# Retention and expert FFN: gate and MLP channel-major, head norm one stage earlier, expert loop one stage longer

## The diff under test

In the retention the gate is projected with the weights stationary, so it comes out with channels on the partitions; the head norm is scaled on tokens, transposed first in the next step, given scale and bias per partition by ScalarE on its way out of PSUM, and multiplied by the gate on VectorE. W1 is applied channel-major too, so that GELU writes the operand of W2 directly and four transposes and a copy go. The sum of squares moves from stage 5 to stage 4, and its division by 16 into ScalarE's Square. On TensorE, Wo now follows the query-key projection. In the FFN loop the down projection runs three tiles behind the load in place of two, weights are copied two tiles ahead into a ring of six, and the oscillator tables' angle reduction and the loads of the inverse decays run inside the loop.

```diff
...
                         wait(act, s["ytok_ready"], g + 1)
                         act.activation(yc[:, v].rearrange("p a b -> p (a b)"), b_y[:, 0:256], ACT.Copy) \
                            .then_inc(s["yc_sb"], 1)
+                        wait(act, s["yc_sb"], g + 1)
+                        wait(act, s["var_ready"], g)
+                        act.activation(sq[:], yc[:, v], ACT.Square, scale=DH ** -0.5).then_inc(s["sq_ready"], 1)
+                    if on(5):
+                        g = t - 5
+                        wait(act, s["halved"], 1)
+                        wait(act, s["gyt_ready"], g + 1)
+                        wait(act, s["gy_ready"], g)
+                        act.activation(ynT[:], b_xz[:, 0:256], ACT.Identity,
+                                       scale=gn[:, 0, layer(g):layer(g) + 1],
+                                       bias=gn[:, 1, layer(g):layer(g) + 1]).then_inc(s["ynT_sb"], 1)
...
-                    if on(7):
-                        g = t - 7
-                        wait(act, s["ht_ready"], g + 1)
-                        wait(act, s["w2_ready"], g)
-                        act.activation(hT[:].rearrange("p a b -> p (a b)"), b_t, ACT.Copy) \
-                           .then_inc(s["hT_sb"], 1)
-                    if on(3):
-                        raw_scores(t - 3, 1)
...
-                    if on(5):
-                        g = t - 5
-                        wait(act, s["gyt_ready"], g + 1)
-                        wait(act, s["wo_ready"], g)
-                        act.activation(gyT[:].rearrange("p a b -> p (a b)"), b_xz[:, 0:256], ACT.Copy) \
-                           .then_inc(s["gyT_sb"], 1)
-                    if on(4):
-                        g, v = t - 4, (u - 4) % RING
-                        wait(act, s["yc_sb"], g + 1)
-                        wait(act, s["var_ready"], g)
-                        act.activation(sq[:], yc[:, v], ACT.Square).then_inc(s["sq_ready"], 1)
...
-                        wait(act, s["ht_ready"], g)
-                        act.activation(h[:].rearrange("p a b -> p (a b)"), b_t, ACT.Gelu_apprx_tanh) \
-                           .then_inc(s["h_sb"], 1)
+                        wait(act, s["w2_ready"], g)
+                        act.activation(hT[:].rearrange("p a b -> p (a b)"), b_t, ACT.Gelu_apprx_tanh) \
+                           .then_inc(s["hT_sb"], 1)
...
-                    if on(2):
-                        g, v = t - 2, (u - 2) % RING
-                        wait(pool, s["gate_ready"], g + 1)
-                        wait(pool, s["gy_ready"], g - 3)
-                        for dst, tab in ((gs, gns), (gb, gnb)):
-                            row = spread(tab[:, bass.ds(layer(g), 1), :], 1, 2)
-                            ins = pool.tensor_tensor(dst[:, v], gate[:, v], row, ALU.mult)
-                        ins.then_inc(s["gsb_ready"], 1)
...
@@ -518,6 +500,15 @@
                     w = (u - 3) % RING
                     if isinstance(t, int) and t == 5:
                         pe.wait_ge(s["loaded_w"], 16 * N_W)
+                    if on(5):
+                        g, v = t - 5, (u - 5) % RING
+                        wait(pe, s["xzT_sb"], t)
+                        wait(pe, s["yn_ready"], g + 1)
+                        for c in range(2):
+                            ins = pe.transpose(b_xz[:, c * P:c * P + P], yc[:, v, c], eye)
+                        ins.then_inc(s["gyt_ready"], 1)
+                    if on(3):
+                        scores(t - 3, w, 1)
                     if on(3):
...
-                    if on(7):
-                        if on(2):
-                            wait(pe, s["qkT_sb"], t - 1)
-                        wait(pe, s["h_sb"], t - 6)
-                        for n in range(4):
-                            ins = pe.transpose(b_t[:, n * P:n * P + P],
-                                               h[:, n // 2, (n % 2) * P:(n % 2) * P + P], eye)
-                        ins.then_inc(s["ht_ready"], 1)
                     if on(3):
-                        scores(t - 3, w, 1)
                         outputs(t - 3, w, 0)
...
-                                ins = pe.matmul(b_sum[:, c * P:c * P + P], hT[:, 2 * c + f],
-                                                w2[:, bass.ds(layer(g), 1), f, :], start=(f == 0),
-                                                stop=(f == 1))
+                                ins = pe.matmul(b_sum[:, c * P:c * P + P], hT[:, f, c * P:c * P + P],
+                                                w2[:, layer(g), f, :], start=(f == 0), stop=(f == 1))
                         ins.then_inc(s["w2_ready"], 1)
...
-                    if on(5):
-                        g, v = t - 5, (u - 5) % RING
-                        if hi > lo:
-                            wait(pe, s["xzT_sb"], t + 1)
-                        wait(pe, s["gy_ready"], g + 1)
+
+                    if on(0):
+                        wait(pe, s["xzT_sb"], t + 1)
+                        wait(pe, s["v_centred"], 2 if t >= GROUPS // 2 else 1)
+                        wait(pe, s["gate_ready"], t)
                         for c in range(2):
-                            ins = pe.transpose(b_xz[:, c * P:c * P + P], yc[:, v, c], eye)
-                        ins.then_inc(s["gyt_ready"], 1)
-
-                    def projections(bank, n, done):
+                            pe.matmul(b_vg[:, c * P:c * P + P], xzT[:, c], wqkvg[:, layer(t), 2, :],
+                                      start=True, stop=True)
+                        pe.matmul(b_vg[:, 256:512], wqkvg[:, layer(t), 3, :], xzT[:, 0:2],
+                                  start=True, stop=True).then_inc(s["vg_ready"], 1)
+                    if on(3):
+                        wait(pe, s["yT_sb"], t - 2)
                         for c in range(2):
-                            ins = pe.matmul(bank[:, 256 * c:256 * c + 256], xzT[:, c],
-                                            wqkvg[:, bass.ds(layer(t), 1), 2 * n:2 * n + 2, :],
+                            ins = pe.transpose(b_y[:, c * P:c * P + P], yT[:, c], eye)
+                        ins.then_inc(s["ytok_ready"], 1)
+                    if on(6):
+                        wait(pe, s["qkT_sb"], min(t - 1, STEPS))
+                        wait(pe, s["xzT_sb"], t + 1)
+                        for f in range(2):
+                            ins = pe.matmul(b_t[:, 256 * f:256 * f + 256],
+                                            w1[:, layer(t - 6), f * P:f * P + P], xzT[:, 2:4],
                                             start=True, stop=True)
-                        ins.then_inc(s[done], 1)
-
+                        ins.then_inc(s["w1_ready"], 1)
                     if on(0):
-                        if not on(5):
-                            wait(pe, s["xzT_sb"], t + 1)
-                        if isinstance(t, int):
-                            wait(pe, s["v_centred"], 2 if t >= GROUPS // 2 else 1)
-                        wait(pe, s["gate_ready"], t)
-                        projections(b_vg, 1, "vg_ready")
+                        wait(pe, s["rot_ready"], t)
+                        for c in range(2):
+                            ins = pe.matmul(b_qk[:, 256 * c:256 * c + 256], xzT[:, c],
+                                            wqkvg[:, layer(t), 0:2, :], start=True, stop=True)
+                        ins.then_inc(s["qk_ready"], 1)
                     if on(5):
                         g = t - 5
                         if on(7):
                             wait(pe, s["x_next"], t - 6)
                         elif on(3):
                             wait(pe, s["kv_taken"], 2 * t - 4)
-                        wait(pe, s["gyT_sb"], g + 1)
+                        wait(pe, s["gy_ready"], g + 1)
                         for c in range(2):
                             ins = pe.matmul(b_sum[:, c * P:c * P + P], gyT[:, c],
-                                            wo[:, bass.ds(layer(g), 1), :], start=True, stop=True)
+                                            wo[:, layer(g), :], start=True, stop=True)
                         ins.then_inc(s["wo_ready"], 1)
-                    if on(6):
-                        if on(7):
-                            wait(pe, s["hT_sb"], t - 6)
-                        wait(pe, s["xzT_sb"], t + 1)
-                        for c in range(2):
-                            ins = pe.matmul(b_t[:, 256 * c:256 * c + 256], xzT[:, 2 + c],
-                                            w1[:, bass.ds(layer(t - 6), 1), :], start=True, stop=True)
-                        ins.then_inc(s["w1_ready"], 1)
-                    if on(0):
-                        wait(pe, s["rot_ready"], t)
-                        projections(b_qk, 0, "qk_ready")
-                    if on(3):
-                        wait(pe, s["yT_sb"], t - 2)
-                        for c in range(2):
-                            ins = pe.transpose(b_y[:, c * P:c * P + P], yT[:, c], eye)
```

(213 more changed lines are left out.)

30 lines of the change are left out of this document (8 added, 22 removed).

## The computation

```python
# retention layer i (after a layer norm with ln_scale, ln_bias)
Y = einsum(att * Dm, V)                       # per head
Y = (Y - mean(Y)) * rsqrt(var(Y) + EPS)       # per head of 16 channels
Y = Y.reshape(B, S, D) * gn_s + gn_b
Yr = (swish(x @ Wg) * Y) @ Wo + X
X = gelu(layer_norm(Yr) @ W1[i]) @ W2[i] + Yr
# FFN: shared expert for all tokens, one of 8 routed experts per token
acc + swiglu(where(top_id == e, xs, 0), wg, wu, wd)
# oscillator
state = (v * cos(t * freqs) + v * k_sh) * g
mem = cumsum(state * decay) / (decay + 1e-6)   # decay = gamma ** t
```

## Where the time went without the edit

| quantity | value |
|---|---|
| time, median of 3 | 777.83 us (776.98 to 779.89) |
| profiled execution, own time | 788.07 us |
| its span | 786.3 us |
| busy over the span | PE 589.0, DVE 631.5, ACT 334.9, POOL 324.8 us |
| 220 to 280 us (retention): busy of 60 us | PE 55.65, DVE 58.27, ACT 36.83, POOL 28.15 us; TensorE clock 1.00 |
| one retention step (start of the yT transposes, 252.01 to 263.91 us) | 11.90 us |
| the scalar operation on 128x16 (L779), the two on the gate tables (L825, L831), the four-wide xz (L808), means at 200 to 320 us | 584, 407 and 407, 582 ns |
| the same xz operation at 440 to 560 us, with GpSimd idle beside it | 343 ns |
| transposes of h (L536), four a step | 0.66 us |
| 560 to 580 us (end of the first FFN): busy of 20 us | PE 0.00, DVE 14.56 us; DMA share 0.88 |

### One profiled run, no edit

How to read it: one execution, slowest core, us unless ns; L and a number is a source line. 1 busy time by engine, 2 the same in 40 slices (tenths; PEclk the granted TensorE clock), 3 DMA queues, 4 the chain that set the end, 5 groups by cost and what they waited for, 6 DMA issues and landing times. The chain is left out here.

```text
span 786.3 us, 13139 instructions
## 1 busy us (share of the span) xinstructions
PE 589.0 (75%) x3944; PEld 425.8 (54%) x3944; DVE 631.5 (80%) x1896; ACT 334.9 (43%) x744; POOL 324.8 (41%) x308
## 2 busy tenths in 40 slices
PE   0578789999899999999987768789019842278793
PEld 0344556666666666666654555589015521265793
DVE  5867899999999999999998566746965999855463
ACT  0243556556566566566553212167024401012482
POOL 2334344544544544544541007747111645106473
PEclk9877899999999999999999556989659966559997
DMA  9809000000000000000000020122730000001234
GB/s 312 305 27 137 0 1 3 1 1 3 1 1 1 1 2 2 1 2 1 1 2 1 0 88 17 50 70 82 107 75 0 1 0 0 0 1 38 61 93 133
DMA packets 33492, 31.90 MB, mean 41 GB/s; under 512 B 4352, under 2 KB 30080, under 8 KB 32896
## 3 DMA queue, kind: packets, MB, share of 16 engines
q1 hardware_dynamic: 28464, 23.44, 12.6%
q0 software_dynamic: 2560, 5.26, 1.9%
q10 hardware_dynamic: 2400, 2.36, 0.9%
HBM read 21.32 MB, written 9.74 MB: 39 GB/s over the span
## 5 line engine op out<-in xcount | busy, mean ns | idle before, releaser
L438 POOL TENSOR_TENSOR att<-att,small 128x512 f32<-128x512 f32 x64 | 83.7, 1308 | 176.8 <-ACT att L346 176.8
L491 PE MATMUL banks<-qexp,qkT 64*128 64x512 f32 x256 | 77.0, 680 | 0.0
L579 PE MATMUL banks<-wqkvg,xzT 128*128 128x256 f32 x256 | 72.5, 413 | 2.7 <-ACT xzT L386 2.7
L468 POOL TENSOR_TENSOR qk<-cosq,sinq 128x512 f32<-128x512 f32 x32 | 43.9, 1370 | 58.9 <-DVE sinq L732 58.8
L808 DVE TENSOR_SCALAR xz<-resid,mv,rs 128x128 f32<-128x128 f32 x128 | 66.4, 578 | 1.6 <-DVE rs L174 0.3
L386 ACT ACTIVATE xzT<-banks,lnsb 128x512 f32<-128x512 f32 (+1 forms) x38 | 27.0, 710 | 94.3 <-PE banks L562 94.3
L976 POOL DMA_INDIRECT rows_back<-ffn_yt,ffn_xt x48 | 49.4, 1030 | 38.5 <-DVE ffn_yt L1227 37.9
L562 PE MATMUL banks<-small,xz 128*128 128x128 f32 x128 | 23.3, 300 | 51.3 <-DVE xz L808 51.3
L579 PEld LDWEIGHTS banks<-wqkvg,xzT 128*128 128x128 f32 x256 | 50.6, 209 | 14.6 <-issue 4.5
L367 ACT ACTIVATE qexp<-qkT,small 128x256 f32<-128x256 f32 x128 | 54.6, 497 | 1.0
L1095 PE MATMUL banks<-ffn_xtT,ffn_wt 128*128 128x128 f32 x384 | 54.3, 287 | 0.1
(11 more groups left out here) (232 smaller groups left out, 1488.3 us busy)
## 6 DMA issues: line engine op xcount, KB each, us to landing
rows_in<-zero_rows SPq DMA_DIRECT2D x2, 1548.0 KB, 16.7
ffn_xt<-rows_in SPq DMA_DIRECT2D x48, 64.5 KB, 1.9
rot<-in_rot SPq DMA_DIRECT2D x3, 1024.0 KB, 13.7
routed_sb<-in_routed SPq DMA_DIRECT2D x1, 3072.0 KB, 11.6
rdec_tab<-power_rows SPq DMA_DIRECT2D x16, 128.0 KB, 7.5
ffn_yg<-rows_back SPq DMA_DIRECT2D x8, 256.0 KB, 7.7
rot<-in_rot ACTq DMA_DIRECT2D x1, 1024.0 KB, 13.2
w<-in_W SPq DMA_DIRECT2D x2, 512.0 KB, 7.2
```

What stands on the lines that cost most here:

```text
L438: pool.tensor_tensor(att[:, c, HALF:HEADS], att[:, c, HALF:HEADS], spread(causal.unsqueeze(1), 1, HALF), ALU.mult) \
L468: pool.tensor_tensor(qk[:, v].rearrange("p a b c -> p (a b c)"), cosq[:].rearrange("p a b -> p (a b)"), sinq[:].rearrange("p a b -> p (a b ...
L491: ins = pe.matmul(b_att[:, 4 * hh:4 * hh + 4, :], qkT[rows, v, 1, c], qexp[rows, v % 2, c], start=True, stop=True)
L579: ins = pe.matmul(bank[:, 256 * c:256 * c + 256], xzT[:, c], wqkvg[:, bass.ds(layer(t), 1), 2 * n:2 * n + 2, :], start=True, stop=True)
```

## On the chip

New time over old: 1.094, so slower.

The changed kernel takes 854.7 us (median of 10 runs, 850.8 to 862.5) against 780.4 us (10 runs, 777.0 to 790.0) before: 1.094 times as long, 95% interval 1.089 to 1.099. The profiled execution took 855.7 us, its span 853.5 us.

A forecast was written before the change was run, and what follows sets the result against it. The prediction took a ring through Wo to bound the full retention step, at 12.1 us. From 777.8 us, +6 for some 27 steps, -3 for the drain and -7 for the first FFN gave 774 us, range 752 to 791.

The forecast's parts named there:

- a ring through Wo: Full retention step: xz transposes, Wo, residual add, norm, next xz close a ring of 11.90 us, at most 0.33 us slack.
- the key-value product cost 0.2 us: Full retention step: a later key-value product adds 0.2 us to the estimate of 12.1 us a step.
- VectorE's arc gets 1.2 us shorter: Full retention step: the arc loses 0.5 us of scalar op and, if GpSimd no longer runs beside xz, 0.7.
- TensorE's arc from the xz transposes to the end of Wo grows by 1.4 us: Full retention step: W1, query-key projection and yT transposes ahead of Wo add 1.73 us; with the smaller terms +1.43.
- Only two prices: Full retention step: the sum counts changes of the arcs and lost slack, with no term for TensorE's clock.
- The first FFN saves 7 us: First FFN: decay loads and angle reduction inside the loop save 10 us; a loop with more work gives 3 back.
- The second FFN stays as it is: Second FFN: no term in the forecast's sum.
- The drain: Retention steps behind the last full one: without the copy of h they give back 3 us.
- The strongest way to be slower: Retention: xz still collides with GpSimd, +0.7 us a step, 19 us more, 793 us; slower overall was given 0.28.

## Looking back

### Why the prediction was wrong

The prediction gave 774 us, a full retention step of 12.1 us and 7 us saved in the first FFN. Measured were 854.7 us, steps of 13.35 us at full TensorE clock and 14.64 on average, and 2 us saved.

The main cause: the change took work off engines but lengthened the order in which they hand work to each other. In each step TensorE waits for xz, the layer norms' output that VectorE makes, and VectorE waits for what TensorE makes from it before it can make the next xz. Such a closed chain of hand-overs is called a ring here; the time once around is the least that a step can take. The change put W1 and the query-key projection ahead of Wo, the head-norm transposes and the second scores ahead of the key-value matmuls, and the head norm's squares, one stage earlier, into the same step. A step at full clock then took 13.35 us where the old one took 11.9. With Wo alone put back to its early place it took 13.40, with the key-value matmuls alone 12.87, with both 12.51, and with ScalarE's squares moved ahead too 12.30. In these four VectorE's waits were for the squares and the key-value product (1.49 and 0.87 us), for Wo (2.27), for the squares (1.49) and for the key-value product (0.69): each time another ring held the step. With the waits so made TensorE's granted clock fell to about 0.89 of full, that is, it ran part of the time at 1.2 in place of 2.4 GHz, with the four xz transposes at 1.09 in place of 0.63 us.

The shares follow from kernels that undid the causes one after the other. With matmuls added that fill TensorE's waits, the clock was 1.00 and the time 820.8 us: 34 us are the clock's. With Wo and the key-value matmuls put back to early places as well, and a smaller filler, 793.4 us: 27 us are TensorE's order. With ScalarE's squares moved ahead too, 784.4 us: 9 us less, of which 5 came in the 24 full steps. Undone the other way round, the orders first and the clock after them, the two shares are 26 and 35 us (828.4, then 793.4 us). The last time is that of the old kernel within the measurement, but its full steps are still 0.4 us longer; the stretch behind them is 12 us shorter instead. The FFN and table part alone, with the old retention, took 786.8 us and is no part of the loss.

Point by point:

- *VectorE's sum is not what will bound the step; a ring through Wo will.* Right in kind, and the decisive idea. Moving only Wo behind the query-key projection in the old kernel made its steps 13.68 us and the kernel 826.9 us. But it was only one ring of several. In the changed kernel, moving Wo early again gave 853.2 us, nothing: VectorE's wait moved from Wo to the squares (1.49 us) and to the key-value product (0.87 us). The prediction had the key-value product cost 0.2 us, and no ring through it. TensorE's arc, its part of that ring, from the xz transposes to the end of the key-value matmuls, grew from 7.35 to 8.85 us (252.43 to 261.28); VectorE's, from the product to the end of xz, is 4.24 us (261.40 to 265.64). Together with the two hand-overs that is the 13.35 us step. This is the first step of the argument that failed.
- *VectorE's arc gets 1.2 us shorter, 0.7 of it because GpSimd no longer runs beside xz.* The xz operations did fall, from 2.07 to 1.11 us, more than thought. But GpSimd's mask of the scores then began beside the reciprocal roots' chain: one multiply of 128x20 took 1.06 us in place of 0.17. So the collision moved within the same arc, and with the waits for the key-value product the arc from the residual add behind Wo to the end of xz fell only from 6.92 us (262.68 to 269.60) to 6.67 (258.97 to 265.64), where 5.9 was counted. The Trainium skill ("SBUF — State Buffer", section "Who interferes with whom") says that a VectorE instruction with two SBUF inputs contends with a GpSimd instruction that reads SBUF. By that rule this multiply, whose two inputs lie in SBUF, may wait for all of the mask; the trace agrees, as the multiply ended at 262.73 us and the mask at 262.69.
- *TensorE's arc from the xz transposes to the end of Wo grows by 1.4 us, to 5.95.* It measured 6.50 us (252.43 to 258.93): among other things the outputs waited 0.31 us for VectorE's mask, which now stands behind the multiply by the gate, and the value and gate projections took 0.98 us where they took 0.87 before.
- *Only two prices, longer or shorter arcs, and TensorE at full clock.* This is the second step that failed: the clock was not in the sum at all, and it cost 34 us, nearly half the loss. The Trainium skill ("TensorE: Matmul & The Clock Gate", Part 1) says that the clock has two levels, set by how busy the array has been. The filled kernel, faster by 34 us for doing more work, agrees.
- *The first FFN saves 7 us.* The sign was right, the size not: 2 us. The end behind the loop fell from 29.4 us (552.62 to 581.99) to 15.4 (629.8 to 645.21), 14 us and not 10. But the loop itself grew by 12 us and not by 3: the tile loads now stand between the decay loads on one queue, and TensorE waited 9.0 us for tiles behind the first.
- *The second FFN stays as it is.* The prediction had no term for it, but its loop changed too. It took 98.4 to 101.7 us in the eight kernels with the new loop and 95.4 and 96.7 us in the two with the old, so the two FFNs together win nothing. No run tells which part of the new loop costs this.
- *The drain, the steps behind the last full one, gives back 3 us.* It gave 1.2: 71.2 us (455.34 to 526.53) in place of 72.4.
- *The strongest way to be slower, 793 us.* It named the collision with GpSimd alone. The collision came, but elsewhere, and with it a second ring and the clock.

What stays open: why the clock fell in this kernel, and not in the old kernel with Wo late; why the stretch behind the full steps became 12 us shorter once orders and squares were put back; and how the 0.4 us between the 12.30 us step with orders, squares and filler and the old 11.91 divides between the remaining wait for the key-value product (0.69 us) and the collision (1.1 us). No run moved GpSimd's mask by itself, so the price of the collision is read from rows alone.

### What to carry to other kernels

In a software pipeline whose engines each run a fixed program, a step can be set by the longest closed chain of hand-overs and not by the fullest engine: before an operation is moved down one engine's program, add up every arc from what starts the step to what the other engine needs to start the next, not only the arc that is being edited. Undoing one of several rings of like length changes nothing, so look at where the wait went and not only at the time. And where a change adds waits on TensorE, allow for two prices: the waiting itself, and a slower clock for the work behind it, which here was 34 of 74 us and in the old kernel with Wo late did not come.

### What the runs showed of the hardware beyond what was expected

- Added matmuls with an unused result made the kernel 34 us faster (854.7 to 820.8), at a granted clock of 1.00 in place of 0.89.
- The old kernel with Wo late kept a clock of 1.00 with TensorE busy 11.22 of 13.67 us and one wait of 2.30 us for xz in each step; the changed kernel with both orders back had 10.47 of 12.51 us busy in a step at full clock, one such wait of 1.73 us, and a clock of 0.84 to 0.89 over its 60 us stretches. These runs do not tell what makes the difference.
- VectorE operations on 128x20 that take 0.17 to 0.18 us alone took 1.06, 1.22 and 1.28 us when they began 0.25, 0.07 and 0.03 us behind a GpSimd operation of 1.27 us. That was in the changed kernel, in the old one with Wo late and in the one with both orders, squares and filler. A different operation of the roots' chain was hit each time, so in these kernels a shift of GpSimd's start only chose another victim.
